# A ones matmul beside each head tile of the last batch, and a separate plan for that batch

**Profiler page.** How to read it: one execution, slowest core, us unless ns; L and a number is a source line. 1 busy time by engine, 2 the same in 40 slices (tenths; PEclk the granted TensorE clock), 3 DMA queues, 4 the chain that set the end, 5 groups by cost and what they waited for, 6 DMA issues and landing times.

```text
span 1932.4 us, 20834 instructions
## 1 busy us (share of the span) xinstructions
PE 1639.0 (85%) x6481; PEld 739.5 (38%) x6481; DVE 1066.5 (55%) x1904; ACT 817.6 (42%) x1514; POOL 221.9 (11%) x201
## 2 busy tenths in 40 slices
PE   6678869989799997999799998999799869876893
PEld 3335525433443344433453344334443334322220
DVE  4334465747367654757377645757376736475301
ACT  1112202556236542656146632655246624652650
POOL 5003102100220003100220003000210021000000
PEclk6778857999789888989799888989889888886855
DMA  2000012011210312020200312030210221202001
GB/s 48 22 22 6 17 33 46 11 39 28 59 20 1 77 23 50 6 63 16 61 20 2 77 32 43 6 77 2 58 20 9 58 48 20 59 17 47 23 1 34
DMA packets 33875, 62.90 MB, mean 33 GB/s; under 512 B 15958, under 2 KB 18142, under 8 KB 33760
## 3 DMA queue, kind: packets, MB, share of 16 engines
q1 hardware_dynamic: 32672, 60.94, 14.6%
q0 software_dynamic: 1088, 0.53, 0.3%
HBM read 18.56 MB, written 4.53 MB: 12 GB/s over the span
## 4 chain that ended last, share of the span: by engine, by line
PE 47%; issue 27%; DVE 9%; SPq 7%; ACT 5%; DMA 4%; POOL 2%; DVEq 0%; POOLq 0%; ACTq 0%
PE ps L1256 46%; DVE mx L1202 4%; DMA kp<-k3l 3%; SPq L632 3%; ACT p L935 2%; SPq L606 2%; DVE x L1151 1%; SPq L654 1%; POOL x L739 1%; DVE x L1156 1%; DVE mv L1054 1%; POOL mv L732 0%; DMA invw<-inverse_sums 0%; SPq L614 0%; DVE mx L1198 0%
## 5 line engine op out<-in xcount | busy, mean ns | idle before, releaser
L1202 DVE TENSOR_REDUCE mx<-ps 128x1 f32<-128x512 f32 x1024 | 645.3, 684 | 275.2 <-PE ps L1256 274.8
L935 ACT ACTIVATE p<-ps 128x512 f32<-128x512 f32 x1024 | 552.7, 600 | 352.7 <-PE ps L1256 350.9
L1256 PE MATMUL ps<-kp,qp 63*128 63x512 f32 x1024 | 430.8, 523 | 127.9 <-DMA kp<-k3l 87.6
L1256 PE MATMUL ps<-qp,kp 64*128 64x512 f32 x1024 | 403.3, 496 | 25.2 <-ACT p L935 20.4
L1256 PEld LDWEIGHTS ps<-qp,kp 64*128 64x128 f32 x1024 | 175.3, 203 | 364.9 <-ACT p L935 227.4
L1256 PE MATMUL ps<-p,vt 128*32 128x512 f32 x2048 | 305.2, 671 | 4.9 <-ACT p L935 4.2
L1256 PEld LDWEIGHTS ps<-kp,qp 63*128 63x128 f32 x1024 | 184.9, 208 | 249.7 <-DVE mx L1202 123.3
L900 ACT ACTIVATE p<-ps 128x512 f32<-128x512 f32 x128 | 76.4, 597 | 230.9 <-PE ps L1256 226.9
L1256 PE MATMUL ps<-p,vT 128*128 128x512 f32 x256 | 149.2, 678 | 0.1
L771 POOL TENSOR_TENSOR acc<-acc,p 128x512 f32<-128x512 f32 x96 | 126.5, 1317 | 172.2 <-ACT p L900 172.2
L1198 DVE TENSOR_REDUCE mx<-ps 128x1 f32<-128x512 f32 x128 | 85.9, 689 | 52.3 <-PE ps L1256 52.0
(11 more groups left out here) (189 smaller groups left out, 1490.1 us busy)
## 6 DMA issues: line engine op xcount, KB each, us to landing
qp<-q3h SPq DMA_DIRECT2D x128, 64.0 KB, 2.4
kp<-k3h SPq DMA_DIRECT2D x128, 64.0 KB, 2.5
xin<-in_x SPq DMA_DIRECT2D x8, 512.0 KB, 5.2
x<-inverse_sums SPq DMA_DIRECT2D x8, 512.0 KB, 3.7
acc<-inverse_sums SPq DMA_DIRECT2D x16, 256.0 KB, 3.5
qp<-q3l SPq DMA_DIRECT2D x64, 64.0 KB, 2.4
kp<-k3l SPq DMA_DIRECT2D x64, 64.0 KB, 2.5
x3a<-x SPq DMA_DIRECT2D x8, 512.0 KB, 3.8
```

The source lines that it names most:

```text
L935: a.activation(p3[:, s % 2, i, :], ps[:, SB + (u + 1) % 3, :], ACT.Exp).then_inc(sem("p3_ready"), 1)
L1202: v.tensor_reduce(mx3[:, i, c, h:h + 1], ps[:, bank, :], AX.X, ALU.max).then_inc(sem("mx3_ready"), 1)
L1256: return nc.tensor.matmul(o, l, r, start=start, stop=stop)
```

**Timings so far.**

- median of 3 runs: 1929.61 us (1924.23 to 1934.01)
- the profiled execution, its own time: 1934.16 us
- its span in the profile: 1932.4 us
- mean granted TensorE clock (1 is 2.4 GHz): 0.847
- TensorE matmul busy: 1639.0 us (85%)
- VectorE busy: 1066.5 us (55%)
- ScalarE busy: 817.6 us (42%)
- the chain that ended last: TensorE matmuls: 47%
- granted clock, 1780 to 1820 us, and 1820 to 1840 us: 1.00, 0.59
- TensorE busy, 1780 to 1800 us: 17.91 of 20 us
- TensorE busy, 1887 to 1910 us: 2.56 of 23 us

**Computes.**

```python
x = _L0_conv_ref(x, ...)   # non-local block
x = _L1_conv_ref(x, ...)   # wavelet block
x = _L2_conv_ref(x, ...)   # attention, one head of 128 channels
x = _L3_conv_ref(x, ...)   # attention, 8 heads of 16 channels, then an MLP
...
# inside the last one
attn = jnp.einsum('bhdi,bhdj->bhij', q, k) * temp[None]
attn = jax.nn.softmax(attn, axis=-1)
out = jnp.einsum('bhdj,bhij->bhdi', v, attn)
```

**Modification.** The last batch's window gets a plan of its own, LAST, with the tables of STEADY and one entry more, `"beside": 74`. With it, a matmul of ones (64 rows x 128 by 64 rows x 512) follows each head tile: in the second group after all 64, in the first group after the even ones of each step before lap 74, 28 in all. It takes the half of the rows that the head tile doesn't use, and writes a bank that nobody reads then. The fill of one ones matmul (128 rows) in lap 85 goes from STEADY as well, and so from all the windows but the first, where it was.

```diff
@@ STEADY
-    "fill": "0000...0001000...000",    (a single 1, at lap 85)
+    "fill": "0000...0000000...000",
+}
+LAST = {
     ...                                (the tables of STEADY)
+    "fill": "0000...0000000...000",
+    "beside": 74,
 }
@@ Laps
-        name = stage if self.plan is STEADY_PLAN else f"{stage}.{bt.b + bt.off}"
+        name = f"{stage}.{bt.b + bt.off}" if self.plan is FIRST_PLAN else stage
@@ Batch
+    def is_last(self):
+        return isinstance(self.b, int) and self.b >= B - 1
@@ Plan
+        self.beside = table.get("beside", 0)
...
+LAST_PLAN = Plan(LAST, (1, None, 0), 3)
@@ walk, window
-        at.plan = STEADY_PLAN
+        at.plan = LAST_PLAN if bt.is_last() else STEADY_PLAN
@@ tensor engine
+            def beside(i, bank):
+
+                rows = slice(SPAN * (1 - i % 2), SPAN * (2 - i % 2))
+                mm(ps[:, bank, :], ones_r[rows, :], ones_r[rows, :].unsqueeze(1).to_broadcast([SPAN, 4, 128]))
@@ tensor engine, passes, after a head tile
                             mm(ps[:, SB + (u + 1) % 3, :], part(kp[rows, m, :], j), half(qp[rows, m, :], h)).then_inc(sem("s3_ps"), 1)
+                            if plan.beside and not attention and (g or p < plan.beside and i % 2 == 0):
+                                if g == 0 and q == 0:
+                                    wait(pe, sem("v3_ready"), bt, NH)
+                                beside(i, MB + i % 2 if g else XB)
```

More of the change, by code:

```diff
@@ L177 @@
     },
-    "fill": "00000000000000000000000000000000000000000000000000000000000000000000000000000000000001000000000000000000000000000000000000000000000000000000000000000000000000000000",
+    "fill": "00000000000000000000000000000000000000000000000000000000000000000000000000000000000000000000000000000000000000000000000000000000000000000000000000000000000000000000",
+}
+LAST = {
+    "laps": 164,
+    "scores2": (0, 1, 2, 3, 4, 5, 6, 7, 8, 9, 10, 11, 12, 13, 14, 15),
+    "values2": (1, 2, 3, 4, 5, 6, 8, 8, 10, 11, 12, 12, 13, 14, 15, 16),
+    "copy2": (8, 16),
+    "den2": (9, 17),
+    "inv2": (10, 18),
+    "spread2": (12, 20),
+    "out2": (16, 26),
+    "base2": 0,
+    "rec2": (9, 17),
+    "vt": (0, 86),
+    "packed": (2, 86),
+    "tiles": ("00000222222122230011111111111101111110111111111110211110200111110000000000000000000000000000000000000000000000000000000000000000000000000000000000000000000000000000",
+              "00000000000000000000000000000000000000000000000000000000110000011011111112111000000000000000000000000000000000000000000000000000000000000000000000000000000000000000",
+              "00000000000000000000000000000000000000000000000000000000000000000000000000000000000000000000111111111111112111111111111111111111111111110011221111122121000000000000"),
+    "turned": {"DVE": (64, 77, 152), "PE": (66, 81, 156), "ACT": (66, 81, 156), "SP": (67, 82, 157)},
+    "moved": (82, 110),
[8 rows of a table added]
+        },
+        "DVE": {
[6 rows of a table added]
+        },
+        "ACT": {
[6 rows of a table added]
+        },
+        "Pool": {
+            "L1": {0: 0},
+            "Q2": {4: 14},
+            "Q3": {4: 48},
+            "TL": {8: 84},
+            "L0": {26: 144},
+            "HN": {4: 5},
+        },
+        "SP": {
+            "L1": {0: 0},
+            "Q2": {0: 0},
+            "Q3": {0: 0},
+            "TL": {15: 93},
+            "L0": {0: 93, 18: 131, 29: 148, 30: 151},
+            "HN": {0: 0, 2: 1, 3: 2},
+        },
+    },
+    "fill": "00000000000000000000000000000000000000000000000000000000000000000000000000000000000000000000000000000000000000000000000000000000000000000000000000000000000000000000",
+    "beside": 74,
 }
```

**Outcome.** Faster: a run takes 1.0% less time than it did.

The changed kernel took 1910.81 us (median of 4 runs, 1909.73 to 1912.08); the kernel before, run beside it, 1931.81 us (4 runs, 1924.23 to 1935.13). The ratio is 0.9897, with a 95% interval of 0.9865 to 0.9929: about 21 us less. The profiled execution took 1912.08 us, its span is 1910.3 us.

The account below looks back on a forecast made before the run. TensorE was taken to bound the last batch's half-clock stretch. From 1929.6 us, minus 18 for slow steps sped up, plus 3 for the first group's ones, came 1914.6; predicted 1914 us, range 1904 to 1927.

Parts of the forecast that it names:

- The main cause: Last batch's second head group: ones matmuls restore partners beside head tiles; the clock holds or soon returns, saving 18 us.
- The step's gain: Last batch's second group: a step takes 4.06 us at half clock, 2.66 us at full clock, 1.40 us apart.
- The number of steps: Last batch, 1826 to 1887 us: 15 slow steps; if two stay slow, 13 x 1.40 = 18 us saved.
- The partner costs nothing: Second group: head tile and ones start and end together, 0.79 us at half clock; the partner was expected to cost little.
- The first group's cost: Last batch's first group: 28 ones matmuls ahead of same-half maximum tiles, estimated 0.1 us each, cost 3 us.
- The fill and the plan: All steady windows: removing one 0.47 us fill matmul each gains some 2 us or loses as much; counted zero.
- The rival: Second group: pairs don't restore the clock, 64 more matmuls at half clock, about 1939 us; slower by over 0.5%: chance 0.06.

**Why the prediction was right.**

**The main cause.** In the last batch's second head group TensorE ran at half clock from about 1823.5 us to the group's end at 1889 us; the ones matmuls beside its head tiles bring the full clock back soon: in the four profiles where one of them ran at half clock in this group, it was back 0.4 to 6.2 us after the first such one started. Taking away those 64 matmuls alone, and leaving the rest of the change, gave back all of the gain: 1931.2 us, against 1930.9 us for the kernel before and 1910.8 us for the change. With only the 24 ones of the group's first six steps, and none in the first group, the kernel took 1913.2 us (beside 1932.4 for the kernel before). Between the same two copies the group took 72.4 us before and 51.4 us after, 21.0 of the 22.1 us between the two profiles.

**The step's gain.** The forecast took 4.06 us for a step at half clock and 2.66 us at the full clock, 1.40 us apart. That was exact: the changed kernel's steps measured 2.66 us. It rested on a stretch of the same kernel with the same instructions at the other clock.

**The number of steps.** The forecast had 15 slow steps and left two of them slow, 18 us saved. Measured were 21.0 us, which is 15 steps (15 x 1.40 = 21.0). This is the term that was mis-sized: before, all 16 of the group's products with the values were slow (1.93 us), after it only the first, at 1822.8 us. That was partly luck. With ones in the first six steps only, where the group's instructions up to the return are the same, two were slow in both profiles, as forecast, and the half clock lasted 10.2 us instead of 3.4.

**The partner costs nothing.** The forecast read from an earlier batch that two tiles in different halves of the rows run together. In the changed kernel head tile and ones start 0.01 us apart and both last 0.79 us at half clock, and four head tiles at half clock took 2.21 us up to their product with the ones and without. So the forecast counted nothing for the second group's partners, and that was right. The Trainium skill, in "TensorEngine Tiling (Array Packing)", section "Key Properties", says that different tiles can load weights and multiply in parallel; by that rule the partner is free, and the trace agrees. It was not free elsewhere: with the same 64 matmuls over all 128 rows each cost 0.90 us in a step, and the kernel took 1986.9 us in its one run.

**The first group's cost.** The forecast charged 3 us for 28 ones matmuls ahead of maximum tiles. The price of one was about right (the step grew by 0.14 us with two of them in it), but the group took 45.8 us instead of 46.0, from its first maximum to the reduction that ends them: what the ones cost, an earlier return of the clock gave back, and the forecast had no term for that. Counted from the first maximum, the clock came back after 15.0 to 16.3 us in the six profiles with these ones, and after 19.3 and 19.4 us in the two without. Of those two the one with 24 ones in the second group also took 46.0 us in the first. They are worth nothing either way, but they show the ones' effect on the clock a second time.

**The fill and the plan.** Counted as zero; the kernel with everything but the second group's ones came to a ratio of 1.0015 (0.9981 to 1.0048) to the kernel before. The start of the last batch's maxima lay between 1749 and 1758 us in the seven profiles without the fill and at 1756 us in the one with it, so no trace shows an effect of the fill by itself.

**The rival.** The strongest counter-case was that the pairs don't bring the clock back, 1939 us. It didn't happen in any of the four runs of the change. What the forecast had not seen is how the half clock is held. It took the partner as needed all through, as in the earlier batches. But with ones in the first six steps only, and none in the first group, the kernel took 1913.2 us, and its last 28 us of single head tiles ran at a granted clock of 1.00 with TensorE 79% busy (22.17 of 28 us). The same tiles at half clock kept TensorE 92% busy (62.73 of 68 us) and the clock at 0.50. In most executions each of the two levels holds itself in this stretch; the ones push it from the lower to the upper one.

**How sure the push is.** It is a matter of chance without ones and happened every time with them. All fifteen runs with ones from the group's first step on took at most 1916.9 us; of the 46 without any in this group (36 of the kernel before and ten with the second group's ones taken away) four did. The kernel before took 1910.1 to 1938.6 us over 32 runs beside the experiments, and the changed kernel 1909.7 to 1912.1 us over four. With ones only from the ninth step on, one profile shows the clock coming back by itself 13 us ahead of them, and another shows 34 us at 0.50 that end within 1 us of the first ones matmul; the median of ten such runs, 1921.1 us, is what seven lost steps give. The Trainium skill, in "TensorE: Matmul & The Clock Gate", Part 1, says that the activity monitor isn't aligned with the kernel, so that one kernel warms up at different points from run to run; the runs here agree that the point varies, but by far more than the 0.5 us that the page gives: with the same instructions in the group up to the return, the half clock lasted 3.4 us in one profile and 10.2 us in two others. Why single tiles so rarely bring the full clock back is open.

**What to carry to other kernels.**

When a stretch runs at half clock with TensorE busy, look for another stretch of the same instructions at the full clock: if it holds there, a short push after the stall may be enough, as 24 matmuls gave 19 of the 21 us here. Put the push in rows that the real matmuls leave free, where it cost nothing here; matmuls over all rows cost 0.90 us each and brought nothing. And time a kernel whose clock has two levels often: a single run of a variant can show a return that the variant didn't cause.

**What the runs showed of the hardware.**

TensorE's share of busy time doesn't tell whether the clock comes back. At 0.50 it was 92% busy for 68 us (head tiles alone) and 100% busy for 57 us (with matmuls over all rows between them) and stayed at 0.50, that is at 1.2 GHz; at 1.00, 2.4 GHz, it was 79% busy for 28 us and stayed there. The Trainium skill, in "TensorE: Matmul & The Clock Gate", Part 1, says that activity releases the throttle; if the profile's busy share is taken for that activity, the rule fails here, and the measurement decides. What brought the clock back soon was a partner in the other half of the rows beside each head tile, four pairs a step. Without ones the first two head tiles of a step also ran at once (1855.53 and 1855.54 us, at half clock), and with that one pair a step the clock rarely came back. How many pairs it takes wasn't measured.

Alternating a matmul over 64 rows with one over 128 rows put 0.72 us between starts at half clock, where head tiles with partners over the other 64 rows followed each other, pair by pair, at 1820.89, 1821.49, 1821.91 and 1822.37 us, 0.42 to 0.60 us apart.
